# Quantising the feed-forward weights in pieces inside the attention steps, and moving attention's prologue in among the queries

### What is the reference?

```python
x = x + xattn(layernorm(x), ctx, ctx, Wq, bq, Wk, bk, Wv, bv, Wo, bo)   # 16 heads of 16; ctx is 64 x 257 x 256
x = mamba_layer(x, norm_w, in_proj_w, conv_w, conv_b, dt_bias, A_log, D, gate_norm_w, out_proj_w)
x = x + ffn(layernorm(x), W1, b1, W2, b2)

def bitlinear(x, W, b):                       # W1 is 1024 x 256, W2 is 256 x 1024
    w_scale = clip(mean(abs(W)), 1e-5, None)
    Wq = clip(round(W / w_scale), -1.0, 1.0) * w_scale
    x_scale = clip(max(abs(x), axis=-1, keepdims=True), 1e-5, None)
    xq = clip(round(x * (127.0 / x_scale)), -128.0, 127.0) * (x_scale / 127.0)
    return einsum('bnd,hd->bnh', xq, Wq) + b
ffn = bitlinear(gelu(bitlinear(x, W1, b1)), W2, b2)
```

### What does the change do?

The feed-forward's weights leave the query phase. They are loaded in eight pieces of 256 KB into the buffer of the Mamba output weights (`w_out`, free until then, which also holds the normalised tokens in the query phase), during the first steps of attention. Iterations 2 to 5 sum the absolute values of the pieces, iteration 6 makes the two scales, iterations 7 to 10 clip, round, transpose (through `pP`, the probabilities' PSUM bank) and copy one piece in every second step; the store to DRAM and the load of `w_out` follow later. Attention's prologue, with the small arithmetic on Mamba's decay parameters, moves into the query phase, between its last queries; the functions are those of attention's prologue with the buffers and semaphores made common to both phases. The output bias is added to `x` on GpSimd, one tile in an iteration, and no longer in the query phase. The multiply of `w_out` by the gate's weights moves from attention's end to Mamba's start. The iterations that were one loop (1 to 10) become one written out, a loop, one written out, and a loop.

```diff
...
-        xn = sb("q_xn", [P, NT, D])
+        xn = sh.w_out
...
+                spread_q()
+                ctx_low(0)
+                q_low(4)
                 bias_parts()
-                pool.wait_ge(in_bo, 16)
-                for m in range(4, NP):
-                    for t in range(4 * (m - 4), 4 * (m - 3)):
-                        x_bias(t)
-                    q_low(m)
+                ctx_low(1)
+                q_low(5)
+                q_low(6)
+                keys_low()
+                q_low(7)
...
-                for m in range(NP):
-                    if m % 2 == 0 and m + 2 < NP:
-                        root(m // 2 + 1)
-                    if m + 1 < NP:
-                        tokens_t(m + 1)
-                    query(m)
-                act.wait_ge(tailT_ps, 1)
-                act.activation(tailT[:], pV[:, 0:DC * B].rearrange("p (c b) -> p c b", c=DC),
-                               ACT.Copy).then_inc(tailT_ok, 1)
-                for i in range(8):
-                    ffn_t(i)
+                root(1)
+                tokens_t(1)
+                query(0)
+                root(2)
+                tokens_t(2)
+                query(1)
+                tokens_t(3)
+                query(2)
+                root(3)
+                tail_t()
+                tokens_t(4)
+                query(3)
+                ctx_t(0)
+                tokens_t(5)
+                query(4)
+                ctx_t(1)
+                tokens_t(6)
+                query(5)
+                tokens_t(7)
+                query(6)
+                act.wait_ge(in_v, 64)
+                keys(0)
+                keys(1)
+                query(7)
+                act.wait_ge(a_split, 4)
+                act.activation(sh.a_lo[:, :], sh.a_lo[:, :], ACT.Exp).then_inc(aexp_ok, 1)
+                act.activation(sh.a_hi[:, :], sh.a_hi[:, :], ACT.Exp).then_inc(aexp_ok, 1)
...
-                    dve.tensor_reduce(wsum[:, i:i + 1], wrow[i], AX.X, ALU.add, apply_absolute_value=True
-                                      ).then_inc(wsum_ok, 1)
+                    dve.memset(at.ctxT[:, i, :, :, S:SW], 0.0).then_inc(at.pad_ok, 1)
+                    dve.memset(at.kT[:, i, :, :, S:SW], 0.0).then_inc(at.pad_ok, 1)
+                normalise(0)
+                normalise(1)
+                normalise(2)
                 dve.wait_ge(in_kv, 32)
-                for part, x in ((at.wk, wk), (at.wv, wv)):
-                    high_part(dve, part[:, 0], x[:]).then_inc(high_ok, 1)
-                chain = Chain(dve, setup, 5)
-                chain.begin(0)
-                dve.wait_ge(wsum_ps, 1)
-                chain(dve.tensor_scalar(wscale[:, :], pS[:, 0:2], 1.0 / (FH * D), Q_EPS, ALU.mult, ALU.max))
-                chain.settled()
-                chain(dve.reciprocal(wrecip[:, :], wscale[:, :]))
-                chain(dve.tensor_scalar(sh.wq[:, :], wscale[:, :], 1.0 / QB, None, ALU.mult))
-                chain.settled()
-                for i in range(2):
-                    chain(dve.tensor_scalar(wrow[i], wrow[i], wrecip[:, i:i + 1], 1.0, ALU.mult, ALU.min))
-                    chain.settled()
-                    dve.tensor_scalar(wrow[i], wrow[i], -1.0, ROUND, ALU.max, ALU.add).then_inc(tern_ok, 1)
-                chain.end()
...
+                split(1, at.wk, wk)
+                normalise(3)
+                split(2, at.wv, wv)
+                dve.wait_ge(tailT_ok, 1)
+                split(3, at.tailT, tailT)
+                dve.wait_ge(rest_ok, 3)
+                tail(0)
+                tail(1)
+                high(0)
...
+                high(1)
+                decays()
...
+                dve.wait_ge(at.v_ps, 1)
+                dve.tensor_tensor(at.v[:, 0, 0:KC * D].rearrange("p (j n) -> p j n", j=KC),
+                                  pX[1][:, :].rearrange("p (j n) -> p j n", j=KC),
+                                  at.bv[:, :].unsqueeze(1).broadcast_to((P, KC, D)), ALU.add).then_inc(at.v_ok, 1)
+                dve.wait_ge(aexp_ok, 2)
+                dve.tensor_scalar(sh.a_lo[:, :], sh.a_lo[:, :], -1.0, None, ALU.mult).then_inc(a_ok, 1)
...
                 tokens_t(0)
-                for m in range(NP):
-                    if m + 1 < NP:
-                        tokens_t(m + 1)
-                    query(m)
-                pe.wait_ge(in_tail, 16)
-                for c in range(DC):
-                    ins = pe.transpose(pV[:, c * B:(c + 1) * B], tail_rows[:, c * P:(c + 1) * P],
-                                       sh.ident[0:B, 0:B])
-                ins.then_inc(tailT_ps, 1)
-                pe.wait_ge(ones_ok, 1)
-                pe.wait_ge(wsum_ok, 2)
-                pe.matmul(pS[:, 0:2], ones[:, :], wsum[:, :], start=True, stop=True).then_inc(wsum_ps, 1)
-                pe.wait_ge(tailT_ok, 1)
-                pe.wait_ge(in_kv, 32)
-                for c in range(DC):
-                    for e in range(DC):
-                        ins = pe.matmul(pV[:, P + c * B:P + (c + 1) * B], wv[:, e, c * P:(c + 1) * P], tailT[:, e, :],
-                                        start=(e == 0), stop=(e == DC - 1))
-                ins.then_inc(vtail_ps, 1)
-                for i in range(8):
-                    j, half = i // 2, i % 2
-                    pe.wait_ge(tern_ok, j // 2 + 1)
-                    if i >= 2:
-                        pe.wait_ge(wT_ok, i - 1)
-                    for n in range(4 * half, 4 * half + 4):
-                        if j < 2:
-                            src = wrow[0][:, n * D + j * P:n * D + (j + 1) * P]
-                        else:
-                            src = wrow[1][:, (n % 2) * FH + (4 * (j - 2) + n // 2) * P:][:, 0:P]
-                        ins = pe.transpose(pW[i % 2][:, (n % 4) * P:(n % 4 + 1) * P], src, sh.ident[:, :])
-                    ins.then_inc(wT_ps, 1)
+                tokens_t(1)
+                query(0)
+                tokens_t(2)
+                query(1)
+                tokens_t(3)
+                query(2)
+                tail_t()
+                tokens_t(4)
+                query(3)
+                ctx_t(0)
+                tokens_t(5)
+                query(4)
+                vtail()
+                ctx_t(1)
+                tokens_t(6)
+                query(5)
+                tokens_t(7)
+                query(6)
+                keys(0)
+                keys(1)
+                query(7)
+                values()
...
+        SUMS, SCALE, QUANT, SPLIT = 2, 6, 7, 11
...
+            for j in range(1, BT + 1):
+                step(BT + j, j, 1)
+            if first_sum:
+                first_sum()
+            with eng.Fori(SUMS, SCALE) as t:
                 for j in range(1, BT + 1):
-                    step(t * BT + j, j, t)
+                    step(t * BT + j, j, t, sums=t - SUMS)
+            for j in range(1, BT + 1):
+                step(SCALE * BT + j, j, SCALE, scale=True)
+            with eng.Fori(QUANT, SPLIT) as t:
+                for j in range(1, BT + 1):
+                    step(t * BT + j, j, t, quant=t - QUANT)
             with eng.Fori(SPLIT, NT - 1) as t:
                 for j in range(1, BT + 1):
-                    step(t * BT + j, j, t)
-                    if split and j % 2 == 0:
-                        split(t - SPLIT, j // 2 - 1)
+                    step(t * BT + j, j, t, parts=t - SPLIT)
...
+                    if 4 <= k < 8:
+                        w1_rows(k - 4)
+                    if 8 <= k < 12:
+                        w2_rows(k - 8)
+                    if k in (51, 53, 55, 57):
+                        out_weights(k // 2 - 25)
                     if k in (48, 50):
+                        sp.wait_ge(wT_ps, FREE + 2 * W_JOBS - (50 - k) // 2)
                         weights(k // 2 - 24)
                     if k >= 52 and k % 2 == 0:
                         weights(k // 2 - 24)
+                    if k == 53:
+                        sp.wait_ge(wT_ok, 2 * W_JOBS)
+                        sp.dma_start(sh.w1T_dram, at.w1T[:]).then_inc(at.out_wT, 16)
+                        sp.dma_start(sh.w2T_dram, at.w2T[:]).then_inc(at.out_wT, 16)
...
+                def bias(t):
+
+                    x = sh.x[:, ds(t, 1), :].rearrange("p a d -> p (a d)")
+                    pool.tensor_tensor(x, x, at.bo[:, :], ALU.add).then_inc(bias_ok, 1)
...
+                    if j == 3:
+                        bias(t)
+                    if parts is not None and j % 2 == 0:
+                        split(parts, j // 2 - 1)
 
                 def last():
                     lane_spread(B - 1, 1)
-                    pool.wait_ge(sh.in_wo, 4 * 16)
-                    pool.wait_ge(sh.in_p, N_PARAMS * 16)
-                    pool.tensor_tensor(sh.w_out[:], sh.w_out[:],
-                                       sh.gate_w[:, :].unsqueeze(2).broadcast_to((P, CH, D)), ALU.mult
-                                       ).then_inc(gated_ok, 1)
-                low(0, 0)
...
```

(136 more changed lines are left out.)

248 lines of the change are left out of this document (131 added, 117 removed).

### Where does the old version spend its time?

The page is one execution under the profiler, slowest core; times in us unless marked ns, Lnnn a source line. Parts: engine busy times, 40 slices in busy tenths (PEclk is TensorE's granted clock), DMA queues, the critical chain, the costliest instruction groups (busy, mean ns, idle before and its releaser), DMA issues. The chain is left out here.

```text
span 1141.6 us, 32239 instructions
## 1 busy us (share of the span) xinstructions
PE 1046.7 (92%) x11660; PEld 891.0 (78%) x11660; DVE 877.1 (77%) x2283; ACT 675.3 (59%) x1550; POOL 584.0 (51%) x712
## 2 busy tenths in 40 slices
PE   5799999999999999957999999999999999996797
PEld 4588888888888888846888888887988888884364
DVE  5666677777667776767889898898989899876775
ACT  5555555555555666645747666674747656561386
POOL 4966666666666777744443634444353535350400
PEclk9799999999999999977999999999999999998599
DMA  7111111111221222020000000000000000001001
GB/s 233 56 39 41 45 38 38 37 37 37 78 78 65 66 65 65 1 75 0 3 1 0 0 0 0 0 0 0 0 0 0 0 0 0 1 2 43 5 29 42
DMA packets 33248, 34.83 MB, mean 31 GB/s; under 512 B 14313, under 2 KB 22953, under 8 KB 32946
## 3 DMA queue, kind: packets, MB, share of 16 engines
q1 hardware_dynamic: 33202, 34.23, 10.1%
HBM read 31.07 MB, written 3.15 MB: 30 GB/s over the span
## 5 line engine op out<-in xcount | busy, mean ns | idle before, releaser
L1374 DVE SCALAR_TENSOR_TENSOR xc<-m_pC,conv_w,xc 128x248 f32<-128x248 f32 (+2 forms) x576 | 223.7, 458 | 13.1 <-ACT xc L1172 12.2
L684 ACT ACTIVATE prob<-a_pS,nmax 128x257 f32<-128x257 f32 x256 | 119.3, 472 | 177.0 <-DVE nmax L731 159.4
L1172 ACT ACTIVATE xc<-m_pC,conv_b,conv_w 128x256 f32<-128x256 f32 x192 | 97.9, 562 | 117.2 <-PE m_pC L1508 117.2
L1508 PE MATMUL m_pC<-m_xrTs,w_high 128*128 128x256 f32 x768 | 149.8, 298 | 18.6 <-DVE xc L1374 16.5
L1508 PEld LDWEIGHTS m_pC<-m_xrTs,w_high 128*128 128x128 f32 x768 | 114.8, 193 | 31.3 <-DVE xc L1374 21.7
L65 POOL TENSOR_TENSOR kT<-kT_in,kT 128x257 fp32r<-128x257 f32 x128 | 88.5, 692 | 70.3 <-ACT kT L672 70.0
L1128 POOL TENSOR_TENSOR sz<-xc,sz 128x512 f32<-128x512 f32 x64 | 84.0, 1313 | 76.1 <-DVE xc L1397 76.0
L731 DVE TENSOR_REDUCE nmax<-a_pS 128x2 f32<-128x514 f32 x128 | 88.7, 693 | 39.1 <-PE a_pS L891 37.9
L65 POOL TENSOR_TENSOR ctxT<-ctxT_in,ctxT 128x512 fp32r<-128x512 f32 x64 | 75.9, 1186 | 74.5 <-DVE ctxT L60 74.5
L865 PE MATMUL a_pX<-ctxT,wk 128*128 128x258 f32 x768 | 109.3, 292 | 0.0
L875 PE MATMUL a_pX<-wv,ctxT 128*128 128x256 f32 x768 | 107.2, 289 | 0.0
(11 more groups left out here) (234 smaller groups left out, 2329.9 us busy)
## 6 DMA issues: line engine op xcount, KB each, us to landing
ctx_rows<-in_ctx SPq DMA_DIRECT2D x64, 256.0 KB, 2.6
w_stage<-in_in_w SPq DMA_DIRECT2D x8, 388.0 KB, 3.2
x_all<-in_x SPq DMA_DIRECT2D x4, 512.0 KB, 7.1
w<-in_w SPq DMA_DIRECT2D x2, 1024.0 KB, 10.0
w_out<-in_out_w SPq DMA_DIRECT2D x4, 512.0 KB, 3.8
sz<-in_in_w SPq DMA_DIRECT2D x2, 1024.0 KB, 6.0
out<-f_y SPq DMA_DIRECT2D x16, 128.0 KB, 1.7
w1T_dram<-w1T SPq DMA_DIRECT2D x1, 512.0 KB, 2.6
```

The lines of the kernel that those rows point to most:

```text
L684: act.activation(prob[:, i, g, 0:S], pS[:, half, 0:S], ACT.Exp, bias=nmax[:, i, c, half:half + 1], accum_out=rsum[:, i, g:g + 1]).then_inc ...
L1172: act.activation(conv_out(j), pC[s % 2][:, i * W2:(i + 1) * W2], ACT.Identity, bias=conv_b[:, j:j + 1], scale=conv_w[:, j, TAPS - 1:TAPS]) ...
L1374: ins = stt(out, new, conv_w[:, j, TAPS - 1 - k:TAPS - k], out, ALU.mult, ALU.add)
L1508: ins = pe.matmul(pC[s % 2][:, i * W2:(i + 1) * W2], w[:, c, col:col + P].bitcast(F32R), xrTs[:, xp, c, :].bitcast(F32R), start=(n == 0 an ...
```

### How long did it take before?

| what | before |
|---|---|
| time, median of 3 | 1142.23 us (1141.94 to 1143.2) |
| the profiled execution's time, and its span | 1143.39 us, 1141.6 us |
| PE busy | 1046.7 us (92%), 11660 matmuls |
| DVE busy | 877.1 us (77%) |
| ACT busy | 675.3 us (59%) |
| POOL busy | 584.0 us (51%) |
| PE in 40 slices of the span, in tenths | `5799999999999999957999999999999999996797` |
| granted clock in 40 slices, in tenths | `9799999999999999977999999999999999998599` |

### What was predicted before the run?

TensorE, busy 60.00 of 60.00 us in a stretch of attention's steps, was taken to set the end. 1142.2 - 18.0 saved in the opening + 7.0 given back in the steps = 1131.2 us; predicted 1131, range 1126.5 to 1136.

### Faster or slower?

The kernel now needs 0.85% more time.

The changed kernel takes 1152.97 us, median of 8 runs (1147.07 to 1157.05), against 1142.2 us before (1141.65 to 1143.44, 8 runs). The ratio is 1.0085, 95% interval 1.0064 to 1.0106: slower, where the prediction had 1131. The profiled execution took 1148.81 us with a span of 1146.8 us, so it is one of the quicker ones; what the traces add up to is its 5.2 us over the 1141.6 us span of before, and another 4 us of the median lie outside it.

A forecast was written before the change was run, and what follows sets the result against it.

The forecast's parts named there:

- the gating multiply costs nothing where it was moved to: At Mamba's start, GpSimd's multiply falls where the phase still waits for its first tokens: costs about nothing.
- the steps give back 7.0 us: Attention's steps: transposes 3.6 us, weight scale about 1.2 us and stalls perhaps 2.2 us, 7.0 us lost in all.
- the opening: Ahead of attention's steps: 16.7 us saved by earlier first scores plus about 1.3 us at the first row maximum, 18.0 us.
- attention's first scores at 40.2 us: End of the query phase: phase's end and first scores estimated at 40.2 us instead of 56.93, 16.7 us saved.
- ScalarE as the bound of the query phase: Query phase without weights: ScalarE's queries end near 35.2 us, then context and key copies, tail copy and decay exponentials follow.
- VectorE's decay arithmetic: Attention's start: this arithmetic no longer stands ahead of the first row maximum, about 1.3 us more saved.
- 3.6 us for the transposes: Attention's steps: eight groups of four weight transposes on TensorE, pipelined about 0.45 us apart, cost 3.6 us.
- 1.2 us for the scales: Attention's steps: the weight scale, for which TensorE waits through VectorE, takes about 1.2 us.
- 2.2 us for all stalls: Attention's steps: VectorE's clipping and rounding, ScalarE's copies and the additional loop boundaries cost perhaps 2.2 us in stalls.
- a quarter of 2.25 us: VectorE's clipping and rounding in attention's steps, from the first clipping pass's 2.25 us; less than that again in every other step.
- Busy shares: Attention's steps: VectorE 42.88, ScalarE 38.12 and GpSimd 48.10 of 60 us busy, so their added work fits while order leaves slack.
- The rival named in the prediction: Clipping on VectorE delays row maxima, stalling TensorE 1.0 us in each of 16 steps: 1145 us; chance of slower 0.03.

The follow-up runs named there:

- the halves alone: Changed kernel without the weights' transposes and copies, zeros stored (VectorE's half): 1149.24 us; or without clipping and rounding, raw pieces transposed (TensorE's and ScalarE's half): 1140.49 us.

### Why was the prediction wrong?

The forecast was 1131 us, 1126.5 to 1136, 11 us faster than before; measured 1153, 11 us slower. The direction failed, and with it two steps of the prediction: that the gating multiply costs nothing where it was moved to, and that the steps give back 7.0 us.

**The main cause.** Call lead the time by which one VectorE product, which occurs once in every attention step, starts earlier than in the kernel before, and weights' work the summing, scaling, clipping, rounding, transposing and copying of the feed-forward's weights. What the earlier start of attention brought, 16.97 us of lead at the first step, was spent again, most of it in two places: the weights' work in four iterations of the steps, 10.7 us (from 15.78 to 5.11 us of lead), and the gating multiply at Mamba's start, 5.7 us. With both left out (the weights' work missing from the whole kernel, the multiply at its old place, one loop) the kernel took 1129.87 us against 1143.54 us before; with the multiply alone moved, the kernel before took 1149.49 us in place of 1142.65.

The medians of four kernels that all have the moved prologue, the cut loops and the loads say the same, each by its ratio to the kernel before that was run beside it: without both 0.9904 (0.9876 to 0.9932), with the weights' work 1.0015 (0.9968 to 1.0062), with the multiply at Mamba's start 0.9979 (0.9956 to 1.0003), with both, the changed kernel, 1.0085 (1.0064 to 1.0106). By these the weights' work costs 12 to 13 us and the multiply 8 to 9 us, each 1 to 3 us more than in the traces, which is within the intervals; together they make 20.7 us.

The forecast saved 11.0 us, and the profiled execution's span was 5.2 us longer than that of before. The 16.2 us between them, in the prediction's terms: 1.0 us in the opening (16.97 in place of 18.0), 5.9 us in the steps up to sequence 60 (12.9 in place of 7.0), 5.7 us for the multiply, and two stretches that the sum did not have, 2.0 us in attention's last three steps and 1.6 us behind Mamba's first transposes.

**Right: the opening, in the trace.** The prediction put attention's first scores at 40.2 us against 56.93 before. They started at 39.98. It had ScalarE as the bound of the query phase; the last work was VectorE's behind ScalarE's exponentials (ended at 39.36 us) and GpSimd's last low part (39.32 us), side by side. It also held that VectorE's decay arithmetic would no longer delay the first row maximum, worth 1.3 us: that operation started at 40.74 us in place of 59.14, 18.40 us earlier, so 1.45 us came on top of the scores' 16.95. In the profiled execution the granted clock was then 0.87 between 36 and 49 us, and the first key matmuls took 2.74 us instead of 1.69 in the kernel before, so that 17 us of lead remained at the first step. In the run with the prologue moved, one loop and no weights' work, at clock 1.00 in the same stretch, the lead was 18.7 us there (the product at 56.25 us against 74.97). The median of that run showed less, 13.7 us. In its trace 1.8 us went in the steps up to sequence 60, though they had no weights' work, and 2.1 us in the feed-forward phase.

**Failed: "the gating multiply costs about nothing".** The step held that the multiply fills a wait. GpSimd's next own work did start later than the multiply ends (515.87 against 509.39 us), but VectorE was left out. A tensor_scalar from SBUF to SBUF on 16 elements a partition took 5.84 us instead of 0.17 and ended together with the 7.02 us multiply, and everything in Mamba's start hangs on it: TensorE had idled 12.33 us when the first transposes came, against 6.62 before. In the kernel before, the same multiply ran at attention's end, beside VectorE's copies out of PSUM, which kept their 0.69 us, and had ended 2.6 us before that tensor_scalar started. Moved back, the instruction takes 0.17 us again. The Trainium skill, page "SBUF — State Buffer", section "Who interferes with whom", says that VectorE and GpSimd share one pair of SBUF ports, that tensor_scalar can take that pair in its two-port modes, and that the engine which comes second is blocked for the whole of the other's instruction. The traces agree: the batch-norm aggregates beside the multiply ran at their length of before (1.17 us for 16), the tensor_scalar behind them was held until the multiply's end. In which mode it ran no run here shows.

**Failed: "7.0 us given back in the steps".** The terms were 3.6 us for the transposes, 1.2 us for the scales and 2.2 us for all stalls. Against the run with the moved prologue and no weights' work, the eight pieces cost 10.2 us (120.91 against 110.73 us for four iterations), and the scale iteration 0.5 us (28.16 against 27.67 us), less than its term. The transposes took 0.56 us a piece, 4.5 us, where 0.45 us had been put for them, which the row shown for it (0.66 us) does not have. The stalls were the large error: 5.7 us in place of 2.2. VectorE's clipping and rounding took 1.5 us a piece, where a quarter of 2.25 us, 0.56, and less than that again had been put. It makes VectorE late: TensorE waits 1.7 us in all for its copies of the probabilities, and just as much when clipping is there without the transposes. And it makes ScalarE late with its copies out of the PSUM bank that transposed probabilities and transposed weights share: TensorE waits 3.3 us for them, and 0.9 us when the clipping is left out. Busy shares had spoken for slack (VectorE 72%, ScalarE 64% of a stretch), but the work was placed in a chain: copy out, transposes, copy out, transposes, through one bank and three engines whose order is fixed. In the traces the halves alone cost 2.6 us (VectorE's) and 5.5 us (TensorE's and ScalarE's), 8.1 together; the other 2.1 us exist only when both are there. Their medians, 1149.24 and 1140.49 us, order the halves the other way, so these sizes are those of single executions.

The steps also lost about 0.1 us an iteration where they had no weights' work, 1.8 us in 60 steps, in the kernel with one loop as well. The bias on GpSimd is the work that such a step gained; that it is the cause is not shown.

**The rival named in the prediction.** It had VectorE delaying TensorE by 1 us in each of the 16 steps that sum or clip, 1145 us, and 3% for any slower time. The engine was right in part: in the steps that clip the stalls were 0.7 us each, through VectorE's lateness and ScalarE's behind it. The steps that only sum lost nothing against the same steps without sums (110.68 and 110.71 us for four iterations).

**Not in the sum: the clock.** The changed kernel lost 2 us in the last three steps of attention, at clock 0.55 (490 to 500 us) where the kernel before had 1.00, and 1.8 us in the feed-forward phase, which took between 94.5 and 99.2 us in the eleven traces of this study with the same instructions (six of them without the true weights). These vary from execution to execution, and no run here shows what sets them.

**Open.** The median lies 4 us above the profiled execution, and the spread is 10 us in place of 2 to 5. Cutting the loops alone left both as they were (1143.07 us, 1140.71 to 1144.82 in 12 runs). With the prologue moved and no weights' work the spread was 5 us with one loop and 10 us with the loops cut as well; with the multiply moved too, 6 us, and with the clipping but no transposes, 13 us. No one part orders these spreads, and each rests on four to eight runs. One trace caught a pause: without the weights' work, in the first pass through the loop over iterations 7 to 10, TensorE stood 2.57 us for nothing that the profile shows, its clock was 0.57 for the next 8 us, and the step took 12.40 us in place of 6.7. That such a pause is the fetching of code is inferred from the place, not shown: the profile's page counts 35 packets of instructions there and 36 in the changed kernel in place of 27, but also 36 with the loops cut alone, where nothing was lost. The Trainium skill, page "Runtime: NRT & Kernel Launch", section "Instruction fetch mechanics", says that a sequencer fetches its code by its own DMA queue and that crossing into the next block is mostly hidden; no run here shows whether this pause was such a crossing. None of the changed kernel's longer executions has a trace, so that its additional microseconds are such pauses is not shown either.

### What carries over to other kernels?

Before a long GpSimd operation is moved, look at which VectorE instructions it will stand beside: copies out of PSUM went on undisturbed (0.69 us each), one SBUF-to-SBUF tensor_scalar on the critical path was held until its end. Work put into a loop that TensorE fills is not priced by busy shares, but by what it makes late in the fixed order of each engine: here 4.5 us of transposes became 10.2 us, through VectorE's later copies and a shared PSUM bank that ScalarE emptied later. When two parts of a change go together, measure the one that frees time without the one that spends it: here the moved prologue, with the weights' work left out altogether, was 13.7 us faster than the kernel before, and that bounds what the work may cost wherever it is put.

### What did the runs show of the hardware that was not expected?

- A 16-element tensor_scalar of VectorE was held 5.84, 5.83, 5.84, 5.84 and 5.82 us in five kernels by a GpSimd multiply of 7.02 us that had started 1.2 us ahead, and took 0.17 us in the six kernels without it there.
- In one trace a pause of 2.57 us of TensorE was followed by 8 us at clock 0.57, so that the step lost 5.7 us, more than twice the pause.
- Attention's last three steps (sequence 60 to 63) took 12.60 to 14.75 us in traces of near-equal code: 12.60 to 12.89 us at a mean granted clock of 0.93 to 1.00, 13.65 us and more at 0.72 to 0.84. The gaps in TensorE's work were the same in the changed kernel and in the one before (0.8 to 1.2 us each).
